# Fetching one edge tile in 56 row by row, and splitting two tiles in 14 into high and low parts, in a two-layer graph network

**Profile.** One profiled execution on the slowest core, in us unless ns is written; L12 is line 12 of the kernel. 1 busy time (PEld: TensorE's weight loads), 2 busy tenths in 40 slices (PEclk: granted clock), 3 DMA queues, 4 the chain that ended last, 5 costly groups with the idle time before them and its releaser, 6 DMA issues.

```text
span 4034.2 us, 45896 instructions
## 1 busy us (share of the span) xinstructions
PE 3739.7 (93%) x12100; PEld 2161.5 (54%) x12100; DVE 1032.5 (26%) x4357; ACT 476.0 (12%) x1010; POOL 3000.1 (74%) x3145
## 2 busy tenths in 40 slices
PE   5999999999999999999989999999999999999998
PEld 4666666666666666666634444444444444444443
DVE  3221222222122222212113223332322333232232
ACT  0111111111111111111100000000000000000001
POOL 6777777777777777777567777777777777777775
PEclk9999999999999999999999999999999999999999
DMA  5444444444444444444377787877778787877876
GB/s 155 123 124 130 126 130 126 130 123 124 130 126 132 126 130 123 124 130 126 99 217 236 234 246 232 247 233 241 237 236 243 233 248 232 242 237 235 243 233 176
DMA packets 350353, 727.96 MB, mean 180 GB/s; under 512 B 125970, under 2 KB 169602, under 8 KB 350332
## 3 DMA queue, kind: packets, MB, share of 16 engines
q0 software_dynamic: 200704, 616.76, 52.5%
q1 hardware_dynamic: 145898, 107.82, 8.6%
q10 hardware_dynamic: 3730, 3.15, 0.2%
HBM read 683.43 MB, written 44.04 MB: 180 GB/s over the span
## 4 chain that ended last, share of the span: by engine, by line
POOL 57%; issue 18%; PE 18%; DMA 4%; POOLq 1%; ACT 1%; DVE 0%; SPq 0%; ACTq 0%; DVEq 0%
POOL rows L381 57%; PE a_ps L499 9%; PE sum_ps L475 7%; DMA rows<-in_x,src_idx 3%; PE b_ps L522 1%; POOLq L374 1%; DMA rows<-hidden,src_idx 1%; PE sum_ps L469 0%; ACT aT L587 0%; DMA before_cut<-in_dst 0%; POOLq L378 0%; DMA dst_idx<-in_dst_tiles 0%; SPq L250 0%; PE b_ps L520 0%; POOLq L376 0%
## 5 line engine op out<-in xcount | busy, mean ns | idle before, releaser
L475 PE MATMUL sum_ps<-rows,onehot 128*128 128x256 f32 (+1 forms) x6272 | 2252.9, 500 | 198.6 <-DMA rows<-in_x,src_idx 117.8
L381 POOL DMA_INDIRECT rows<-hidden,src_idx x1568 | 1498.1, 955 | 514.8 <-issue 473.1
L381 POOL DMA_INDIRECT rows<-in_x,src_idx x1568 | 1500.7, 957 | 486.8 <-issue 449.4
L475 PEld LDWEIGHTS sum_ps<-rows,onehot 128*128 128x128 f32 x6272 | 1131.0, 190 | 1281.3 <-DMA rows<-hidden,src_idx 495.4
L747 DVE SCALAR_TENSOR_TENSOR z<-own,own_scale,sum_ps 128x256 f32<-128x256 f32 (+1 forms) x224 | 137.4, 614 | 2706.8 <-PE sum_ps L475 2518.1
L699 DVE TENSOR_SCALAR onehot<-iota,dst_rel 128x128 f32<-128x128 f32 x3375 | 697.5, 298 | 8.0
L499 PE MATMUL a_ps<-aT,w1b_s 128*128 128x256 f32 x1792 | 401.7, 382 | 31.6 <-ACT aT L587 31.6
L522 PE MATMUL b_ps<-w2a_s,hT 128*128 128x512 f32 x896 | 393.8, 592 | 0.6 <-ACT hT L587 0.6
L499 PEld LDWEIGHTS a_ps<-aT,w1b_s 128*128 128x128 f32 x1792 | 335.9, 190 | 97.5 <-ACT aT L587 54.1
L522 PEld LDWEIGHTS b_ps<-w2a_s,hT 128*128 128x128 f32 x896 | 170.2, 190 | 191.3 <-issue 187.5
L522 PE MATMUL b_ps<-w2b_s,hT 128*128 128x256 f32 x896 | 225.0, 394 | 0.0
(11 more groups left out here) (58 smaller groups left out, 498.4 us busy)
## 6 DMA issues: line engine op xcount, KB each, us to landing
hidden<-staged SPq DMA_DIRECT2D x112, 256.0 KB, 2.6
own<-hidden SPq DMA_DIRECT2D x112, 256.0 KB
rows<-in_x,src_idx POOLq DMA_INDIRECT x1568, 2.8
rows<-hidden,src_idx POOLq DMA_INDIRECT x1568, 3.8
own<-in_x SPq DMA_DIRECT2D x112, 128.0 KB
resid<-in_x SPq DMA_DIRECT2D x112, 128.0 KB, 3.6
out<-staged SPq DMA_DIRECT2D x112, 128.0 KB, 3.4
dst_idx<-in_dst_tiles SPq DMA_DIRECT2D x225, 7.5 KB
```

The source lines that it names most:

```text
L381: pool.indirect_dma_start(out=rows[:, slot, 0:F_TAB[layer]], out_offset=None, in_=table[layer][0:N_NODES, :], in_offset=bass.IndirectOffse ...
L475: mm = nc.tensor.matmul(into, onehot[:, j % 2, 1 + t, :], rows[:, slot, 0:F], start=(t == 0 and not shared), stop=(t == TILES - 1))
```

**Timings so far.**

| | before |
|---|---|
| median of 3 runs | 4032.3 us |
| profiled execution, its own time | 4036.0 us |
| its span | 4034.2 us |
| granted TensorE clock, mean | 0.991 |
| TensorE busy | 3739.7 us (93%) |
| GpSimd busy | 3000.1 us (74%) |
| VectorE busy | 1032.5 us (26%) |
| ScalarE busy | 476.0 us (12%) |
| chain that ended last | GpSimd 57%, issue 18%, TensorE 18%, DMA 4% |

**Computes.**

```python
def gin_agg(h, src, dst, eps, n):
    return (1.0 + eps) * h + jax.ops.segment_sum(h[src], dst, num_segments=n)

# x: 12500 x 256 f32; src, dst: 200000 edges, sorted by dst
h = gin_agg(x, src, dst, eps1, n)            # layer one, 256 wide
h = relu(relu(h @ W1a + b1a) @ W1b + b1b)    # 256 -> 512 -> 512
h = gin_agg(h, src, dst, eps2, n)            # layer two, 512 wide
h = relu(h @ W2a + b2a) @ W2b + b2b          # 512 -> 512 -> 256
out = layernorm(x + h)
```

**Change tried.** In all rounds but the first of a layer, tile 11 of the fourth window is no longer gathered by GpSimd. Its 128 rows come as 128 DMAs of one row each, in pieces of 512 B, into a tile of their own (`fetched`): 80 are issued by SyncE in chunks of 32, 32 and 16, and 48 by ScalarE in three chunks of 16 set between its other work (`fetch_rows`). The source indices are loaded into the engines' registers, 16 at a time.

The last two tiles of each window are now gathered first and summed last. ScalarE copies them to float32r twice, into SBUF (`high`) and into a PSUM bank, and VectorE subtracts that bank from the rows (`low`). TensorE multiplies the one-hot matrix with both parts as float32r, also for the tile that two windows share. The slots of these two tiles come free when VectorE has made `low`.

```diff
--- before.py
+++ after.py
@@ -47,9 +47,24 @@
 EDGE_ROOM = N_WIN * SPACING
 EVEN = -(-N_NODES // N_WIN)
 
-GROUPS = [[(0, 4), (4, 8), (8, 11), (11, TILES)], [(0, 3), (3, 6), (6, 10), (10, TILES)]]
+SPLIT_0 = TILES - 2
+GROUPS = [[(SPLIT_0, TILES), (0, 4), (4, 8), (8, SPLIT_0)]] * 2
+SPLIT = [1, 1]
+PIECE = 512
+PIECE_T = [PIECE // 256, PIECE // 512]
+PIECES = [[(GROUPS[n][g][1] - GROUPS[n][g][0]) // PIECE_T[n] for g in range(SPLIT[n])] for n in range(2)]
+PER_WIN = [sum(p) for p in PIECES]
 NG = len(GROUPS[0])
+SPLIT_T = TILES - SPLIT_0
 RING = 2 * TILES
+
+FETCH_J, FETCH_T = WINS - 1, TILES - 3
+FETCH_SLOT = (FETCH_J % 2) * TILES + FETCH_T
+ROWS_SEM = 16
+SP_CHUNKS = (32, 32, 16)
+ACT_CHUNKS = (16, 16, 16)
+SP_ROWS, ACT_ROWS = sum(SP_CHUNKS), sum(ACT_CHUNKS)
+PART = 128
 EARLY = 2
 PAD_NODE = 1 << 23
 N_CUT = N_WIN - 1
@@ -89,7 +104,12 @@
 
 
         rows = sb("rows", [P, RING, F_HID])
-        onehot = sb("onehot", [P, 2, 1 + TILES, P])
+        onehot = sb("onehot", [P, 2, 1 + TILES, P], F32R)
+        fetched = sb("fetched", [P, F_HID // PART, PART + 4])
+        sp_idx = sb("sp_idx", [1, SP_ROWS], I32)
+        act_idx = sb("act_idx", [1, ACT_ROWS], I32)
+        high = sb("high", [P, 2, SPLIT_T * F_HID], F32R)
+        low = sb("low", [P, 2, SPLIT_T * F_HID], F32R)
         src_idx = sb("src_idx", [P, WINS, TILES], I32)
         dst_idx = sb("dst_idx", [P, WINS, 1 + TILES], I32)
         dst_rel = sb("dst_rel", [P, 2, 1 + TILES])
@@ -173,10 +193,15 @@
         own_loaded = sem("own_loaded")
         resid_loaded = sem("resid_loaded")
         rows_landed = [sem(f"rows_landed{t}") for t in range(RING)]
+        sp_idx_in = sem("sp_idx_in")
+        act_idx_in = sem("act_idx_in")
+        fetch_landed = [sem(f"fetch_landed{k}") for k in range(P // ROWS_SEM)]
         onehot_built = sem("onehot_built")
         groups_summed = sem("groups_summed")
         shared_used = sem("shared_used")
+        high_done = sem("high_done")
         rel_ready = sem("rel_ready")
+        low_done = sem("low_done")
         z_done = sem("z_done")
         t_ready = sem("t_ready")
         t_read = sem("t_read")
@@ -211,6 +236,33 @@
         ln_chain = sem("ln_chain")
 
         CREDIT = 2 * NG
+        LOW_CREDIT = 2 * max(PER_WIN)
+
+        def pieces_before(w, layer):
+
+            return w * PER_WIN[layer] + layer * N_WIN * (PER_WIN[0] - PER_WIN[1])
+
+        def pieces_to(layer, g):
+            return sum(PIECES[layer][:g + 1])
+
+        def high_bank(layer, n):
+
+            return t_ps[:, 1, :] if layer == 0 else a_ps[:, n % 2, :]
+
+        HIGH_BANKS = [1, 2]
+
+        def piece_tiles(layer):
+
+            for g in range(SPLIT[layer]):
+                t0, t1 = GROUPS[layer][g]
+                for t in range(t0, t1, PIECE_T[layer]):
+                    yield t, t + PIECE_T[layer]
+
+        def part(tile, layer, j, t0, t1):
+
+            F = F_TAB[layer]
+            return tile[:, j % 2, (t0 - SPLIT_0) * F:(t1 - SPLIT_0) * F]
+
         def groups_after(w):
             return w * NG + NG + CREDIT
 
@@ -225,6 +277,30 @@
         def load_flag(eng):
             eng.wait_ge(general_ready, 1)
             return eng.value_load(general_i[0:1, 0:1], min_val=0, max_val=1)
+
+        def gathers_to(j, t, r, layer, first_round):
+
+            if (j % 2) * TILES + t != FETCH_SLOT:
+                return 2 * r + j // 2 + 1
+            return r + 1 + layer + (0 if first_round and j < FETCH_J else 1)
+
+        def load_fetch_idx(eng, idx, p0, n, r, layer, loaded):
+
+            at = ((r * WINS + FETCH_J - layer * N_WIN) * TILES + FETCH_T) * P + p0
+            eng.dma_start(idx[:, :], src[bass.ds(at, n)].rearrange("(a b) -> a b", a=1)).then_inc(loaded, 16)
+
+        def fetch_rows(eng, kind, idx, p0, at, n, layer):
+
+            def blocks(ap):
+                return ap.rearrange("p (c f) -> p c f", f=PART)
+
+            for c in range(at, at + n, ROWS_SEM):
+                _, nodes = nc.values_load_multi_w_load_instructions(
+                    idx[0:1, c:c + ROWS_SEM], [kind], min_val=0, max_val=N_NODES - 1,
+                    skip_runtime_bounds_check_because="each row's DMA checks its own address in the table")
+                for p, node in enumerate(nodes, start=p0 + c):
+                    eng.dma_start(fetched[p:p + 1, 0:F_TAB[layer] // PART, 0:PART],
+                                  blocks(table[layer][bass.ds(node, 1), :])).then_inc(fetch_landed[p // ROWS_SEM], 16)
 
         block_ctx = ctx.enter_context(nc.Block())
 
@@ -335,14 +411,22 @@
                 if layer:
                     load_nodes(resid, F_OUT, x, r0 * WINS, (0, 1), layer, resid_loaded)
 
+                def fetch_chunk(n):
+                    fetch_rows(sp, mybir.EngineType.SP, sp_idx, 0, sum(SP_CHUNKS[:n]), SP_CHUNKS[n], layer)
+
                 def round_steps(r, first):
+                    load_fetch_idx(sp, sp_idx, 0, SP_ROWS, r, layer, sp_idx_in)
                     round_loads(r, layer, False, (0, 1))
                     if not first:
                         store_windows(r - 2, (2, 3), layer)
                     round_loads(r, layer, False, (2, 3))
+                    sp.wait_ge(sp_idx_in, 16 * (r - layer))
+                    sp.nop(nofuse=True)
+                    fetch_chunk(0)
                     sp.wait_ge(z_done, r * WINS)
                     sp.nop(nofuse=True)
                     own_load(r, layer)
+                    fetch_chunk(1)
                     store_windows(r - 1, (0, 1), layer)
                     if layer:
 
@@ -350,6 +434,7 @@
                         sp.wait_ge(z_done, r * WINS + 1)
                         sp.nop(nofuse=True)
                         load_nodes(resid, F_OUT, x, (r - 1) * WINS, range(2, 2 + WINS), layer, resid_loaded)
+                    fetch_chunk(2)
 
                 round_steps(r0 + 1, True)
                 with sp.Fori(r0 + 2, r0 + ROUNDS) as r:
@@ -366,18 +451,21 @@
 
         @block_ctx.gpsimd
         def _(pool):
-            def gather_window(layer, w, j, r):
+            def gather_window(layer, w, j, r, fetched_tile=False):
 
                 pool.wait_ge(src_loaded[j], 16 * r + 16)
                 for g, (t0, t1) in enumerate(GROUPS[layer]):
 
-                    pool.wait_ge(groups_summed, w * NG + g + 1)
-                    if g == NG - 1:
-                        pool.nop(nofuse=True)
-                        pool.wait_ge(shared_used, w + 1 - layer)
+                    if g < SPLIT[layer]:
+                        pool.wait_ge(low_done, pieces_before(w, layer) - 2 * PER_WIN[layer] + pieces_to(layer, g)
+                                     + LOW_CREDIT)
+                    else:
+                        pool.wait_ge(groups_summed, w * NG + g - SPLIT[layer] + 1)
                     pool.nop(nofuse=True)
                     for t in range(t0, t1):
                         slot = (j % 2) * TILES + t
+                        if fetched_tile and j == FETCH_J and t == FETCH_T:
+                            continue
                         pool.indirect_dma_start(out=rows[:, slot, 0:F_TAB[layer]], out_offset=None, in_=table[layer][0:N_NODES, :],
                                                 in_offset=bass.IndirectOffsetOnAxis(ap=src_idx[:, j, t:t + 1], axis=0)
                                                 ).then_inc(rows_landed[slot], 16)
@@ -425,11 +513,12 @@
                     gather_window(layer, first * WINS + j, j, first)
                 with pool.Fori(first + 1, first + ROUNDS) as r:
                     for j in range(WINS):
-                        gather_window(layer, r * WINS + j, j, r)
+                        gather_window(layer, r * WINS + j, j, r, fetched_tile=True)
 
         @block_ctx.tensor
         def _(pe):
             pe.sem_inc(groups_summed, CREDIT)
+            pe.sem_inc(low_done, LOW_CREDIT)
             pe.sem_inc(shared_used, 2)
 
             pe.wait_ge(consts_set, 4)
@@ -459,21 +548,39 @@
                 with pe.Else():
                     pe.nop()
 
-                def sum_window(w, j, r, bank_waits=True, shared=True):
+                def sum_window(w, j, r, bank_waits=True, shared=True, fetched_tile=True):
                     pe.wait_ge(onehot_built, (w + 1) * (1 + TILES))
                     if bank_waits:
                         pe.wait_ge(z_done, w - 1)
                     into = sum_ps[:, j % 2, 0:F]
                     if shared:
-                        slot = ((j + 1) % 2) * TILES + TILES - 1
-                        nc.tensor.matmul(into, onehot[:, j % 2, 0, :], rows[:, slot, 0:F],
-                                         start=True, stop=False).then_inc(shared_used, 1)
-                    for t0, t1 in GROUPS[layer]:
+                        for n, tile in enumerate((high, low)):
+                            mm = nc.tensor.matmul(into, onehot[:, j % 2, 0, :], part(tile, layer, j + 1, TILES - 1, TILES),
+                                                  start=(n == 0), stop=False)
```

(84 more changed lines are left out.)

**Effect.** Slower: a run takes 47.8% more time than it did.

The kernel takes 5956.8 us, median of four runs (5955.15 to 5959.45), against 4032.4 us before: 1.478 times the time, 95% interval 1.4753 to 1.4816.

The account below looks back on a forecast made before the run. GpSimd's gathers were taken to bound both layers; removing 54 x 1.26 = 68 us gave a floor of about 3964 us, and a little for waits between the chains made 3974 us, range 3955 to 4060.

Parts of the forecast that it names:

- The bound: GpSimd's gathers bound the kernel in both layers, 70.3 us for a round of 56 gathers.
- The value of a gather: Each GpSimd gather takes 0.956 us plus about 0.30 us of issue, 1.26 us; 54 fewer save 68 us.
- the price of one row's DMA: Issuing a one-row DMA on ScalarE or SyncE was expected to take 0.34 us, about 5.8 us a 16-row chunk with register load.
- its worst case: At 0.45 us a row, layer one's round becomes 74.4 us, the time about 4109 us; slower by over 0.5% had chance 0.24.
- The prediction's own sum for ScalarE in layer one: ScalarE's other work, 51 us a round, plus three row chunks of about 5.8 us gives 68.4 us, just under GpSimd's 69.0.
- the cheap end: Back-to-back DMA issues 0.34 us apart, as at the kernel's start, against 0.43 in the loop; one-row DMAs were expected at 0.34.
- SyncE was called safe: SyncE's 80 rows take 27 us a round, beside some 20 us of its own work.
- Layer two has ScalarE nearly free and should take its 34 us: In layer two ScalarE has little other work, so that layer should gain its 34 us from the gathers taken away.

**Why the prediction was wrong.**

- **The bound was right.** That GpSimd's gathers set the kernel before held: with the split alone, which took TensorE's busy time from 3739.7 to 3637.9 us, the time stayed the same (ratio 1.0001). The value of a gather, 1.26 us, held too: with chunks of 6 rows instead of 16 and the other rows left out, the first layer ran at 69.2 us a round, which is 55 gathers of 1.26 us, against 70.6 before.

- **The step that failed is the price of one row's DMA.** The prediction took 0.34 us a row from two plain loads at the start of the kernel, and 0.45 us in its worst case; a row took about 0.75 us on both engines (0.81 on SyncE with an index load counted in). It consists of about 0.57 us for the DMA instruction, which has 2 or 4 pieces of 512 B, and about 0.17 of register instructions and gaps, to which come 1.2 us for loading every 16 indices, for which the prediction's chunks had left about 0.4 and at worst 0.6. So a chunk of 16 rows takes ScalarE 12.0 + 1.2 = 13.2 us and not 5.8. The prediction's own sum for ScalarE in layer one, 51 us of other work and three chunks, gives 91 us a round with that, and 95.9 was measured. The two loads that gave the cheap end took 0.29 and 0.31 us each; they had another form and constant addresses. That the form bears on the price could be seen right behind them in the same trace: the elements of the second load, fetched once more into one partition instead of one element to each of 111, took 5.61 us to issue. Fetching the same rows in one piece each cut the instruction to 0.23 us and the time from 5957 to 4540 us, of which 512 us above the kernel before remain and were not divided further: the main cause of the loss is the issue time of these DMAs on engines whose other work is waited for.

- **SyncE was called safe at 27 us of rows beside some 20 of its own.** At the measured price it is 80 x 0.75 + 5 x 1.2 = 66 us for the rows, and its loop takes 92 us a round in layer one and 98 in layer two with ScalarE's rows left out. This alone takes the time to 5337 us, and ScalarE's rows alone to 5306. They overlap in part: 1313 and 1282 us alone, 1924 together.

- **"Layer two has ScalarE nearly free and should take its 34 us" was wrong by a second mistake.** With the 48 rows of ScalarE alone, a round of layer two took 92.1 us against 70.6 before: the copies for the split stand behind its chunks, and TensorE's sums end with them (6.25 us of waiting behind one chunk of 12.25 us). It is the place of the chunks and not the split itself, for with all the rows and no split TensorE waited 855.5 us for ScalarE's copies of its transposes. Even with chunks of 6 rows layer two took 74.6 us a round: SyncE issues the nodes' own rows and the residual behind its chunks, and VectorE waited 13.31 us for the residual in one such round. The prediction added up the work of each engine, but did not follow what stands behind a chunk.

- **The split is not the cause, though the waits name it.** GpSimd's wait for `low`, 1260 us, is the largest it has after the change. With the split removed and the fetch kept the kernel took 5899 us, and GpSimd waited 1750 us for the source indices instead, against 699 in the full change.

- **TensorE's clock adds a part.** The granted clock fell from 0.991 to 0.800. Three groups of dense products were busy for longer than before, those with W1a 346.3 us against 217.9, with W1b 469.9 against 401.7, with W2b 332.7 against 225.0: together 304 us beside a loss of 1924. How much of this lies on the path was not separated; in one round of layer one the products with W1b took 9.52 us in the first half, at a granted clock of 0.74, and 7.17 us in the second, at 1.00. The levels are read from the weight loads: eight took 1.60 us at a granted clock of 1.00, which is 2.4 GHz, and 3.06 us after 8.91 us of idling at 0.50, which is 1.2. The Trainium skill ("TensorE: Matmul & The Clock Gate", Part 1) names these two levels, 1.2 GHz cold and 2.4 warm, and the trace agrees.

**What to carry to other kernels.**

Before a transfer is moved from GpSimd to the queues of SyncE or ScalarE, price the very instruction: one row, its register work, the load of its index and the form of its access pattern, not a plain load from the trace. Then list, for each place where a chunk of issues goes, what is queued on that engine behind it and who waits for that; the engine's idle share (ScalarE had 88%) says nothing about it. Here 1.26 us of GpSimd were bought with 128 issues of three quarters of a microsecond, which can pay only where nothing that others wait for stands behind them.

**What the runs showed of the hardware.**

- One row as a contiguous piece took 0.228 to 0.232 us to issue; as 2 pieces 0.562 to 0.570, and as 4 pieces 0.577 to 0.584; loads over 128 partitions took 0.333 in the kernel before. So the form counted for more than the bytes or the number of pieces. Whether the extra dimension of the pattern or the number of DMA engines sets it was not separated.
- ScalarE's queue moved 19390 packets with rows in pieces, 9022 with rows in one, and 3730 without fetching: (19390 - 3730) / 2592 = 6.0 packets a row and 2.0. By layer it was 5236 packets for 1296 rows of 2 pieces and 10406 for 1296 rows of 4 pieces, so 4.0 and 8.0 a row. The Trainium skill ("DMA: Bandwidth & Descriptors", "Why a DMA increments its semaphore by 16 and not by 1") says that a DMA issued from these engines runs on the largest number of DMA engines, up to 16, that divides the slowest dimension of both its access patterns, and that each engine used posts an increment of its own. The trace agrees for the rows in pieces: one packet for each piece and one for each increment make 4 and 8. A row in one piece moved 2 packets, as one piece and one increment would.
- A load of 16 indices into registers took 1.2 us, 6 indices 0.94 us on ScalarE, and one index 0.27 us in the kernel before; the prediction had not priced it by any row.
- The same 111 elements, 0.4 KB, took 0.31 us to issue at the start of the kernel before when each went to a partition of its own, and 5.61 us when all went to one partition (start us, us, of the latter):

```profile
2.83 5.61 SPq L250 DMA_DIRECT2D cut_row_i<-in_dst  x1
```
